# Softmax denominators by TensorE, score banks in a ring of three

**Profiler page.** The page is one execution under the profiler, slowest core; times in us unless marked ns, Lnnn a source line. Parts: engine busy times, 40 slices in busy tenths (PEclk is TensorE's granted clock), DMA queues, the critical chain, the costliest instruction groups (busy, mean ns, idle before and its releaser), DMA issues. The chain is left out here.

```text
span 896.4 us, 11572 instructions
## 1 busy us (share of the span) xinstructions
PE 705.6 (79%) x4192; PEld 425.5 (47%) x4192; DVE 636.7 (71%) x806; ACT 392.3 (44%) x587; POOL 301.3 (34%) x246
## 2 busy tenths in 40 slices
PE   4682777681978856486786859899998999999995
PEld 3262224351433433331321334564586887887872
DVE  4679988869987997989589775745416555556574
ACT  2257216364535545632665432404126454546360
POOL 2413122436477347458797450021000000000003
PEclk9776799886899979689998978999998999999998
DMA  3112000040000004020054000028049999999954
GB/s 109 15 60 61 27 0 1 1 119 0 27 0 1 1 5 114 1 98 0 1 211 141 0 1 10 1 75 331 1 145 344 356 374 353 366 352 367 356 194 150
DMA packets 61099, 106.87 MB, mean 119 GB/s; under 512 B 8884, under 2 KB 53440, under 8 KB 61056
## 3 DMA queue, kind: packets, MB, share of 16 engines
q1 hardware_dynamic: 59040, 100.21, 32.4%
q0 software_dynamic: 2016, 6.10, 2.0%
HBM read 92.43 MB, written 13.86 MB: 119 GB/s over the span
## 5 line engine op out<-in xcount | busy, mean ns | idle before, releaser
L1578 DVE SCALAR_TENSOR_TENSOR w_lo<-stage,w_hi 128x1536 f16<-128x1536 f32 x48 | 85.2, 1776 | 91.0 <-ACT w_hi L1316 91.0
L1343 ACT ACTIVATE prob_T<-S 128x1024 f32<-128x1024 f32 x96 | 97.4, 1025 | 106.1 <-PE S L927 101.9
L1554 DVE TENSOR_REDUCE row_max<-AUX 128x1 f32<-128x512 f32 x192 | 120.8, 684 | 29.1 <-PE AUX L904 28.5
L1316 ACT ACTIVATE w_hi<-stage 128x1536 f16<-128x1536 f32 x48 | 71.5, 1490 | 99.6 <-DMA stage<-in_L_ffn_W 95.7
L1468 DVE SCALAR_TENSOR_TENSOR conv<-image,taps,conv 128x1024 f32<-128x1024 f32 x72 | 107.6, 1497 | 10.4 <-ACT conv L1229 8.2
L415 POOL TENSOR_TENSOR prob_sum<-prob_sum,prob_T 128x512 f32<-128x512 f32 x60 | 85.3, 1422 | 72.4 <-ACT prob_T L1343 72.3
L927 PE MATMUL S<-stack_q,stack_k 128*128 128x512 f16 x384 | 101.3, 392 | 2.2 <-ACT prob_T L1343 2.2
L904 PE MATMUL AUX<-stack_k,stack_q 128*128 128x512 f16 x192 | 71.4, 418 | 39.1 <-DVE row_max L1554 24.7
L1112 PE MATMUL S<-sx_T,w 128*128 128x128 f32 x744 | 88.8, 281 | 9.4 <-ACT sx_T L1390 9.4
L1112 PEld LDWEIGHTS S<-sx_T,w 128*128 128x128 f32 x744 | 86.5, 196 | 13.5 <-ACT sx_T L1390 8.8
L416 POOL TENSOR_TENSOR prob_sum<-prob_sum,prob_T 128x512 f32<-128x512 f32 x60 | 90.9, 1514 | 4.7
(11 more groups left out here) (233 smaller groups left out, 1254.0 us busy)
## 6 DMA issues: line engine op xcount, KB each, us to landing
w<-in_L_ffn_W SPq DMA_DIRECT2D x48, 768.0 KB, 6.9
stage<-in_L_ffn_W SPq DMA_DIRECT2D x48, 768.0 KB, 10.8
rel_rows<-rel_or_w SPq DMA_DIRECT2D x12, 392.0 KB, 2.5
rel_or_w<-rel_rows SPq DMA_DIRECT2D x24, 128.0 KB, 3.2
b_s<-in_L_ffn_b SPq DMA_DIRECT2D x16, 192.0 KB, 9.0
slot_in<-bp_row SPq DMA_DIRECT2D x15, 192.0 KB, 2.8
normed_or_o<-slot_in SPq DMA_DIRECT2D x15, 192.0 KB, 9.8
slot_out<-normed_or_o POOLq DMA_DIRECT2D x14, 192.0 KB, 5.7
```

What stands on the lines that cost most here:

```text
L1316: nc.scalar.activation(w2_hi[buf][:, j, :], stage[:, j, :], ACT.Copy, scale=W_SCALE).then_inc(w2_hi_split, 1)
L1343: nc.scalar.activation(prob_T[:, N % PROBS, :, :], S[:, N % 2, :, :], ACT.Exp).then_inc(probs_ready, 1)
L1554: nc.vector.tensor_reduce(row_max[:, r, t, h:h + 1], AUX[b][:, :], AX.X, ALU.max).then_inc(aux_done[b], 1)
L1578: nc.vector.scalar_tensor_tensor(to, src, W_SCALE, high, ALU.mult, ALU.subtract).then_inc(signal, 1)
```

**Timings so far.**

- time, median of 3 runs: 900.81 us (896.74 to 904.29)
- profiled execution: time and span: 896.74 us, span 896.4 us
- busy over the span: PE 705.6, DVE 636.7, ACT 392.3, POOL 301.3 us
- attention (first to last exp): 145.4 to 522.5 us
- sums of probabilities, POOL: 205.2 us busy in 145 to 541 us; most single ones take 1.27 us
- sums of probabilities, DVE: 35.5 us busy in 440 to 541 us
- products with v, PE: 384 instructions, 55.0 us busy
- products of ones with the sums, PE: 6.1 us busy
- exp of 1024 columns, ACT: 96 of them, 97.4 us busy, 1025 ns each
- copy of 512 columns from PSUM, ACT: 597 ns each
- conv taps, DVE, in 145 to 445 us: 48 of them, 70.7 us busy, mean 1474 ns; the median of all 72 is 1285 ns
- last product of ones, PE: waited 6.7 us for POOL's last sum

**Task.**

```python
attn = jnp.einsum('bqc,bkc->bqk', qf * scale, kf)
attn = attn.reshape(B * nh, H, W, H, W) + rel_h[:, :, :, :, None] + rel_w[:, :, :, None, :]
attn = jax.nn.softmax(attn.reshape(B * nh, H * W, H * W), axis=-1)
o = attn @ vf
o = o.reshape(B, nh, H, W, hd) ...          # + ori_q, then the projection
```

**Patch.** Each exp tile now goes through TensorE twice: once with v into OT, and once with a matrix of ones into a bank of its own, DEN, where the products of all eight key tiles add up. GpSimd and VectorE add nothing any more. The bank for DEN comes from the scores: these had two pairs of banks and now have a ring of three single ones, with one exp and one signal per bank of 512 columns. The buffers for exps go from six to eight, each to be free once the ones have read it. ScalarE copies the denominators two steps later in the next half.

```diff
-PROBS = 6
+PROBS = 8
+SB = 3
-DEN_AT, OUT_READ_AT = 1, 1
+DEN_AT, OUT_READ_AT = 3, 1
-SUMS_BY_DVE = (1, 3)
-OUT_LAST_AT = 1
+OUT_LAST_AT = 3
...
-        S = ctx.enter_context(nc.psum_tensor("S", [P, 2, 2, HALF], F32))
+        S = ctx.enter_context(nc.psum_tensor("S", [P, SB, HALF], F32))
         OT = ctx.enter_context(nc.psum_tensor("OT", [P, HALF], F32))
+        DEN = ctx.enter_context(nc.psum_tensor("DEN", [P, HALF], F32))
...
-        def sum_probs(eng, step, N):
...
-            if m % KP == 0:
...
-                eng.tensor_tensor(to, of[:, 0, :], of[:, 1, :], ALU.add).then_inc(done, 1)
-            else:
-
-                eng.wait_ge(*summed_by(N - GH))
-                step(eng.tensor_tensor(to, to, of[:, 0, :], ALU.add))
-                eng.tensor_tensor(to, to, of[:, 1, :], ALU.add).then_inc(done, 1)
...
-                    if g < NG - 1 or n % GH not in SUMS_BY_DVE:
-                        sum_probs(pool, step, N)
...
-                if N >= 2:
-
-                    pe.wait_ge(probs_ready, N - 1)
                 for j in range(2):
                     t = 2 * kp + j
+                    u = 2 * N + j
+                    if u >= SB:
+
+                        pe.wait_ge(probs_ready, u - SB + 1)
                     for k, q in ((stack_k1[p], stack_q1[p]), (stack_k2, stack_q2)):
-                        mm = nc.tensor.matmul(S[:, N % 2, j, :], ...
+                        mm = nc.tensor.matmul(S[:, u % SB, :], ...
-                mm.then_inc(scores_full, 1)
+                    mm.then_inc(scores_full, 1)
...
-            def denominators(i):
-
+            def sums(M, j):
+
+                kp = M % KP
+                t = 2 * kp + j
+                if t == 0 and M:
+                    pe.wait_ge(den_read, M // KP)
                 for r in range(GH):
-                    pe.wait_ge(*summed_by(HALF_STEPS * (i + 1) - GH + r))
-                bank, full = begin(("den", i, 0, 0))
-                for r in range(GH):
-                    mm = nc.tensor.matmul(bank[r * HD:(r + 1) * HD, :], ones32[:, :], prob_sum[:, r, :], start=True, stop=True,
-                                          skip_group_check=True)
-                mm.then_inc(full, 1)
+                    mm = nc.tensor.matmul(DEN[r * HD:(r + 1) * HD, :], ones32[:, :], prob_T[:, (GH * M + r) % PROBS, j, :],
+                                          start=(t == 0), stop=(t == NT - 1), skip_group_check=True)
+                if j == 1:
+                    mm.then_inc(sums_done, 1)
...
                     M, quarter = divmod(STEPS * g + n, GH)
-                    if M and quarter < 2:
-                        values(M - 1, quarter)
-                    i, at_ = divmod(STEPS * g + n, HALF_STEPS)
-                    if i and at_ == DEN_AT:
-                        denominators(i - 1)
+                    if M:
+                        (values, sums)[quarter // 2](M - 1, quarter % 2)
...
                     N = STEPS * g + n
-                    act.wait_ge(scores_full, N + 1)
                     if N >= PROBS:
 
-                        act.wait_ge(pv_done, (N - PROBS) // GH + 1)
-                        act.wait_ge(*summed_by(N - PROBS))
-                    nc.scalar.activation(prob_T[:, N % PROBS, :, :], S[:, N % 2, :, :], ACT.Exp).then_inc(probs_ready, 1)
+                        act.wait_ge(sums_done, (N - PROBS) // GH + 1)
+                    for j in range(2):
+                        u = 2 * N + j
+                        act.wait_ge(scores_full, u + 1)
+                        nc.scalar.activation(prob_T[:, N % PROBS, j, :], S[:, u % SB, :], ACT.Exp).then_inc(probs_ready, 1)
```

More of the change, by code:

```diff
@@ L117, in tail_jobs @@
     jobs = [("wp", n - 1, 0, 0)] if 1 <= n <= KD else []
-    jobs += den_jobs(NG - 1, n)
     if PROJ_AT <= n < PROJ_AT + HT:
@@ L123, in tail_jobs @@
     return jobs
-def den_jobs(g, n):
-    i, at_ = divmod(STEPS * g + n, HALF_STEPS)
-    return [("den", i - 1, 0, 0)] if i and at_ == DEN_AT else []
 JOBS = [("w", ty, 0, 0) for ty in range(3)]
@@ L142 @@
         if g_ < NG - 1:
-            JOBS += front_jobs(g_ + 1, n_) + max_half(g_ + 1, n_, 0) + den_jobs(g_, n_) + max_half(g_ + 1, n_, 1)
+            JOBS += front_jobs(g_ + 1, n_) + max_half(g_ + 1, n_, 0) + max_half(g_ + 1, n_, 1)
         else:
             JOBS += tail_jobs(n_)
-JOBS += [("den", 2 * NG - 1, 0, 0)]
 JOBS += [("proj", t, 0, 0) for t in range(HT, NT)] + [("x2T", k, 1, 0) for k in range(KD)] + [("logits", 1, 0, 0)]
@@ L241, in metaformer_block @@
         den = sa("den", [P, HALF])
-        prob_sum = sa("prob_sum", [P, GH, HALF])
         start = ExitStack()
@@ L350, in metaformer_block @@
         scores_full, probs_ready, pv_done, out_read = sem("scores_full"), sem("probs_ready"), sem("pv_done"), sem("out_read")
-        summed = [sem("summed_pool"), sem("summed_dve")]
+        sums_done, den_read = sem("sums_done"), sem("den_read")
         heads_done = sem("heads_done")
@@ L376, in metaformer_block @@
         combined, out_stored = sem("combined"), sem("out_stored")
[L378 to L382, removed]
         def at(job):
@@ L398, in __call__ @@
                 self.eng.wait_ge(self.s, self.at + self.n)
-        def sum_probs(eng, step, N):
[L402 to L405, removed]
-            if m % KP == 0:
-                if m:
-                    b, n = at(("den", m // KP - 1, 0, 0))
-                    eng.wait_ge(aux_full[b], n + 1)
-                eng.tensor_tensor(to, of[:, 0, :], of[:, 1, :], ALU.add).then_inc(done, 1)
-            else:
-                eng.wait_ge(*summed_by(N - GH))
-                step(eng.tensor_tensor(to, to, of[:, 0, :], ALU.add))
-                eng.tensor_tensor(to, to, of[:, 1, :], ALU.add).then_inc(done, 1)
         def low(eng, to, src, high):
@@ L474, in steps @@
                 do(s, s % 2)
-        banks = [S[:, 0, 0, :], S[:, 0, 1, :], S[:, 1, 0, :], S[:, 1, 1, :], OT[:, :]] + [AUX[b][:, :] for b in range(AUXS)]
+        banks = [S[:, b, :] for b in range(SB)] + [OT[:, :], DEN[:, :]] + [AUX[b][:, :] for b in range(AUXS)]
         com_banks = banks[4:]
@@ L698, in routing_constants @@
                 pool.wait_ge(v_ready, NG)
+                pool.wait_ge(bias_added, 1)
                 pool.memset(zeros[:, :], 0.0).then_inc(zeros_ready, 1)
@@ L722, in _ @@
                         front(g + 1, n)
-                    N = STEPS * g + n
-                    if g < NG - 1 or n % GH not in SUMS_BY_DVE:
-                        sum_probs(pool, step, N)
                     if g == NG - 1 and n == 0:
@@ L920, in scores @@
                         pe.wait_ge(aux_done[b], c + 1)
-                if N >= 2:
-                    pe.wait_ge(probs_ready, N - 1)
                 for j in range(2):
                     t = 2 * kp + j
+                    u = 2 * N + j
+                    if u >= SB:
+                        pe.wait_ge(probs_ready, u - SB + 1)
                     for k, q in ((stack_k1[p], stack_q1[p]), (stack_k2, stack_q2)):
-                        mm = nc.tensor.matmul(S[:, N % 2, j, :], k[:, r, t * P:(t + 1) * P], q[:, r, h * HALF:(h + 1) * HALF],
+                        mm = nc.tensor.matmul(S[:, u % SB, :], k[:, r, t * P:(t + 1) * P], q[:, r, h * HALF:(h + 1) * HALF],
                                               start=(k is not stack_k2), stop=(k is stack_k2))
-                mm.then_inc(scores_full, 1)
+                    mm.then_inc(scores_full, 1)
             def values(M, j):
@@ L936, in values @@
                 if j == 0:
-                    pe.wait_ge(probs_ready, GH * (M + 1))
+                    pe.wait_ge(probs_ready, 2 * GH * (M + 1))
                     if m == 0:
@@ L1019, in _ @@
                 values(2 * KP * NG - 1, j)
-            denominators(2 * NG - 1)
+            for j in range(2):
+                sums(2 * KP * NG - 1, j)
             def ranks():
@@ L1064, in _ @@
             pe.wait_ge(x2_lo, KD)
-            pe.wait_ge(probs_ready, STEPS * NG)
+            pe.wait_ge(probs_ready, 2 * STEPS * NG)
             for f in range(NF):
+                if f == SB:
+                    pe.wait_ge(out_read, 2 * NG)
                 common_hidden(0, f)
@@ L1078, in _ @@
             pe.wait_ge(out_read, 2 * NG)
+            pe.wait_ge(den_read, 2 * NG)
             for job in JOBS[-AUXS:]:
@@ L1303, in denominators @@
             def denominators(i):
-                bank, done = begin(("den", i, 0, 0))
+                act.wait_ge(sums_done, KP * (i + 1))
                 if i:
                     act.wait_ge(heads_done, i)
-                nc.scalar.activation(den[:, :], bank[:, :], ACT.Copy).then_inc(done, 1)
+                nc.scalar.activation(den[:, :], DEN[:, :], ACT.Copy).then_inc(den_read, 1)
             def split_w1(j):
@@ L1515, in epilogue @@
                 if part == 0:
-                    b, n = at(("den", i, 0, 0))
-                    dve.wait_ge(aux_done[b], n + 1)
+                    dve.wait_ge(den_read, i + 1)
```

(2 more changed lines are left out.)

**Predicted.** VectorE was taken to bound the first part of the next group's front, PE the row maxima, with VectorE and GpSimd full in the last group; 900.8 - 32 - 18 + 12 + 1 - 3 = about 861 us, range 840 to 886 us.

**Outcome.** The edit saved 4.6% of the run time.

The changed kernel takes 859.34 us (median, 858.32 to 860.82) against 900.65 us for the one before in the same series: 0.9541 of it, with a 95% interval of 0.9508 to 0.9575, or 41 us less.

The account below looks back on a forecast made before the run.

Parts of the forecast that it names:

- VectorE's time in the two groups of fronts: Fronts built beside attention: some 50 us of VectorE time over two groups come back, 32 us of it taken as path.
- The reciprocals: VectorE beside GpSimd's sums: casts, reciprocals and scalings together have perhaps 15 us more to give back.
- The last group and the end: Last group, rid of GpSimd's 2.5 us a step: 18 us gained; PE's end wait of about 6 us: 3 counted.
- The new products on TensorE: 384 more matmul instructions cost about 54 us busy; much fits into PE's waits, 12 us charged for maxima and last group.
- the dropped products: TensorE's former products for the denominators: dropping them saves 6 us against the new products' 54 us.
- Ring and single exps: Three single score banks hold PE tighter to ScalarE: 1 us cost; 512-column exps cost ScalarE some 17 us off path.

**Why the prediction came true in its total, and which two sizes missed.**

The forecast was 861 us, with 840 to 886 us as its range; measured were 859.34 us, 0.9541 of before (0.9508 to 0.9575). The main cause is the one it named: GpSimd's additions (the sums of the probabilities) held up VectorE's instructions where VectorE sets the pace, in the convolutions. With idle additions of the same rhythm put back on GpSimd into the changed kernel, on which nothing waits, it took 887.74 us; with memsets of the same length in their place it took 860.23 us. So 28 of the 41 us hang on GpSimd reading SBUF beside VectorE, and on no wait for the sums. But two of its terms were mis-sized, a third rests on a wait that lay elsewhere, and that the errors cancel, so that the total came out within 2 us, is luck.

- **VectorE's time in the two groups of fronts.** The forecast found some 50 us of held-up VectorE time and took 32 us of it as path, since part should lie where TensorE bounds. The 50 us was right: from the last row maximum of the first front to that of the third, VectorE was busy 257.5 us before and 208.8 us with the sums left out. (The reciprocals, which the forecast counted in, were not held up: 1742 ns beside sums, 1749 ns without; conversions and scalings made up for them.) The share was the step that failed: 45.0 of these 48.7 us lie in the two convolution stretches, and there the time fell by 44.1 us, from 85.7 to 64.0 us and from 88.3 to 65.9 us. In the changed kernel, with the new products, these two stretches keep 36.5 us of it. Convolutions, roots and scalings are VectorE steps in a chain; the row maxima, where TensorE is near its limit, read PSUM and were never held up (684 to 686 ns in every run).
- **The last group and the end.** Forecast were 18 us for GpSimd's sums in the last group and 3 us for TensorE's wait for the last sum at the end. With the sums left out the last group fell from 99.0 to 76.4 us, by 22.6 us: near the 21 us in size. But the wait was misplaced, here as in the table of the kernel before: the products of ones at the end had no wait for a sum, and the 6.7 us (5.9 us of TensorE's own idle time) are one stop in the middle of this group, where the first half's denominators are due (lines below). How the 22.6 us divide is open. Of VectorE's 44.1 us less busy time (74.1 to 30.0 us), its 28 sums would take some 19 us at 0.69 us each (the median of 16 of them); the rest, an estimate of 25 us, is time held up in them and in other steps (a split of weights went from 2468 to 1757 ns). TensorE stood 5.9 us and ScalarE some 4 us for sums. Idle additions in the changed kernel lengthened this stretch only from 88.9 to 90.1 us, but there TensorE sets the pace and VectorE has no sums.
- **The new products on TensorE.** The busy time was right (51.5 us measured, 54 us estimated; the dropped products took 7.5 us over the whole span, not 6). The charge of 12 us, since much should fit into waits, was the second step that failed. With the sums taken out of the kernel before and nothing in their place it took 829.36 us (822 to 838 by its interval), so the products with the ring and the eight buffers cost some 30 us; the changed kernel with seven eighths of the products left out took 834.68 us, 25 us less than with all. Laid over the stretches, the last group pays most, 12.5 us for 15.8 us more of busy TensorE, which is then busy for 82.9 of its 88.9 us; the stretches of the two fronts before it pay 12.2 us for 23.3 us. So 25 of the 30 us can be placed in the attention. The rest of the difference lies where both kernels do the same work, and there a clock granted lower for a while is part of it (last part).
- **Ring and single exps.** Forecast was 1 us of cost. Alone in the kernel before they gave 899.19 us, 0.9988 (0.9962 to 1.0014): nothing that can be measured. ScalarE's exps took 104.4 us of busy time for 97.4 us, 7 us more and not the forecast 17, off the path either way.

By the runs the sum reads 901 - 44 (convolutions) - 23 (last group) - 5 (elsewhere, not explained) + 30 (products) = 859 us. The forecast had -32, -21, nothing and +13: two errors of 12 and 17 us, the one for the other.

The stop in the last group of the kernel before: two of TensorE's products of ones, then two of GpSimd's additions and VectorE's splits of weights beside them (start us, us, instruction).

```profile
486.36 1.94 PE L955 MATMUL AUX<-prob_sum,ones 128*32 128x512 f32 x8 [5.85 <-DVE prob_sum L416]
...
542.22 1.43 PE L955 MATMUL AUX<-prob_sum,ones 128*32 128x512 f32 x8
```

```profile
481.11 2.78 POOL L415 TENSOR_TENSOR prob_sum<-prob_sum,prob_T 128x512 f32<-128x512 f32 x1
483.96 1.59 POOL L416 TENSOR_TENSOR prob_sum<-prob_sum,prob_T 128x512 f32<-128x512 f32 x1
...
477.19 5.58 DVE L1578 SCALAR_TENSOR_TENSOR w_lo<-w,w_hi 128x1536 f16<-128x1536 f32 x2
```

GpSimd's additions of 1.27 us take up to 2.78 us here beside VectorE's splits, which are long themselves (2.8 us each; 1757 ns in the changed kernel). So each engine holds up the other, and TensorE, idle for 5.85 us up to 486.36 us, waits for the sums of both. At 542.22 us the same products start without such a wait.

How the two engines meet in the convolutions shows in the timeline of the kernel before. First VectorE, then GpSimd (start us, us, instruction):

```profile
169.43 1.21 DVE L1493 TENSOR_TENSOR root_tmp<-head_rstd 128x32 f32<-128x32 f32 x1
170.67 0.19 DVE L1494 SCALAR_TENSOR_TENSOR root_tmp<-root_tmp,head_var 128x32 f32<-128x32 f32 x1
170.89 1.15 DVE L1495 SCALAR_TENSOR_TENSOR head_rstd<-root_tmp,head_rstd 128x32 f32<-128x32 f32 x1
```

```profile
169.32 1.27 POOL L415 TENSOR_TENSOR prob_sum<-prob_sum,prob_T 128x512 f32<-128x512 f32 x1
170.66 1.33 POOL L416 TENSOR_TENSOR prob_sum<-prob_sum,prob_T 128x512 f32<-128x512 f32 x1
171.95 1.26 POOL L415 TENSOR_TENSOR prob_sum<-prob_sum,prob_T 128x512 f32<-128x512 f32 x1
```

The step of L1493, 192 ns by itself, starts at 169.43 us, 0.1 us after GpSimd's addition, and ends at 170.64 us, 50 ns after the addition does (169.32 + 1.27 = 170.59). The next one starts at 170.67 us, in the records 0.01 us after the next addition, and takes only its 0.19 us; it is this addition that takes 1.33 us. The third, at 170.89 us, again ends with the addition that had started at 170.66. A short step can wait for nearly a whole addition of 1.27 us, so it suffers more in proportion than a tap of 1.28 us: in the mean 1023 ns for 192 ns, against 1474 ns for 1284 ns.

The Trainium skill, "SBUF — State Buffer", section "Who interferes with whom", says that a VectorE instruction with two inputs in SBUF contends with a GpSimd instruction that reads SBUF and not with one that only writes it, and that a tensor_reduce does not contend on trn2. The runs agree on all three: small two-input steps took 507 to 688 ns beside idle additions and 192 ns beside memsets, and a reduction of 16 columns in SBUF, which in the kernel before started at 259.80 us, inside a GpSimd addition (259.41 us, 1.27 us long), took the 0.17 us that it takes without one.

**What to carry to other kernels.**

An engine that is off the path can hold up the one that is on it: before the work of GpSimd is called free, compare the mean of VectorE's small two-input steps beside it (here 1023 ns) with the same step where GpSimd adds nothing (192 ns), and see in which stretches that excess lies. In the convolutions, a chain of VectorE steps, the excess came back nearly whole (44.1 of 45.0 us), not at a share. And when the work goes to TensorE, price it stretch by stretch as well: in the last group some 0.8 us of path came with each us of products, and about 0.5 us over the two fronts. TensorE's busy share by itself doesn't give this price: in the row maxima it was over nine tenths too, and yet 15.9 us more of busy time lengthened them by 4.6 us. Last, look where in the span a wait lies before taking it for the end.

**What the runs showed of the hardware that was not expected.**

**GpSimd's writes cost next to nothing.** 420 memsets of 432 ns, 181.5 us of GpSimd's time beside the attention, moved the kernel by 1 us (860.23 for 859.34). Three kinds of one-input step did get longer, all recorded as TENSOR_SCALAR: the conversion of 128x32 (430 ns for 181 ns), that of 128x8 (364 ns for 186 ns) and the step that makes the variances (1455 ns for 1256 ns); one of 128x512 did not (546 ns for 545 ns). Beside idle additions the first took 963 ns. The same page of the Trainium skill says that a tensor_scalar can enter a mode in which it contends with GpSimd at large, which would fit; no run here tried it by itself.

**The clock fell under a busy TensorE.** In the changed kernel's execution the stretch from the first product of the feed-forward layer to the first product of the experts' slots took 113.9 us at a granted clock of 0.97, with the same 623 products that took 109.8 us at 1.00 before. Part of the changed kernel's timeline on TensorE:

```profile
526.72 2.74 PE L947 MATMUL AUX<-w_router,stage 128*128 128x9 f32 x24
529.31 0.38 PE L1001 MATMUL S<-xh,w_hi 128*128 128x512 f16 x1
529.53 0.38 PE L1001 MATMUL S<-xl,w_hi 128*128 128x512 f16 x1
...
530.78 0.63 PE L1001 MATMUL S<-xh,w_hi 128*128 128x512 f16 x1
531.20 0.63 PE L1001 MATMUL S<-xl,w_hi 128*128 128x512 f16 x1
...
534.02 0.38 PE L1001 MATMUL OT<-xh,w_lo 128*128 128x512 f16 x1
534.23 0.38 PE L1001 MATMUL OT<-xh,w_hi 128*128 128x512 f16 x1
...
537.31 0.48 PE L1001 MATMUL DEN<-w_hi,hh 128*128 128x384 f16 x1 [2.27 <-DVE logits L1596]
537.58 0.52 PE L1001 MATMUL DEN<-w_hi,hl 128*128 128x384 f16 x1
```

Products of 512 columns start 0.22 us apart, then 0.42 us apart, then 0.21 us again, without a wait between them: for eight products or so the clock was at the lower of its two levels, 1.2 GHz for 2.4 GHz. What TensorE did shortly before was 24 products of 9 columns, 2.74 us long. After a wait of 2.27 us for VectorE the clock is at the lower level a second time, from 537 to 540.5 us: products of 384 columns take 0.52 us, where they take 0.33 us afterwards. The kernel before ran the same order of work, with the same wait, and stayed at 0.38 and 0.33 us. The run with memsets also kept 1.00 in this stretch, took 109.9 us for it, and had the same time in all, as its last group stood at 0.93 and took 92.4 us. So some 4 us lie in one place in one trace and in another in the next; what decides it wasn't tested, and there is one trace of each kernel.
